# Graph stages of a two-layer network: complement keys, earlier first picks, narrower near sums, the maximum by TensorE, own exponentials moved

**Profile.** One profiled execution on the slowest core, in us unless ns is written; L12 is line 12 of the kernel. 1 busy time (PEld: TensorE's weight loads), 2 busy tenths in 40 slices (PEclk: granted clock), 3 DMA queues, 4 the chain that ended last, 5 costly groups with the idle time before them and its releaser, 6 DMA issues. The chain is left out here.

```text
span 6053.9 us, 62938 instructions
## 1 busy us (share of the span) xinstructions
PE 4724.3 (78%) x18620; PEld 2892.3 (48%) x18620; DVE 4448.6 (73%) x7105; ACT 2636.4 (44%) x4207; POOL 3469.5 (57%) x2221
## 2 busy tenths in 40 slices
PE   5788888888888888707997799917746299959997
PEld 2233333333333333405665688804533176748886
DVE  5988888888888887767887434466876888863444
ACT  5566666666666664504443222213324144422321
POOL 4888888888888887007884244420000388722444
PEclk7788888888888888858998899958877699979998
DMA  1011111111111110440010234442127000102444
GB/s 54 35 43 39 39 42 39 39 39 39 42 39 42 42 42 28 160 47 5 5 5 10 58 108 128 121 153 71 50 94 151 3 5 5 5 26 73 129 128 135
DMA packets 225608, 350.19 MB, mean 58 GB/s; under 512 B 80640, under 2 KB 130816, under 8 KB 222992
## 3 DMA queue, kind: packets, MB, share of 16 engines
q1 hardware_dynamic: 168976, 235.25, 13.1%
q0 software_dynamic: 56320, 111.36, 7.6%
HBM read 254.22 MB, written 92.27 MB: 57 GB/s over the span
## 5 line engine op out<-in xcount | busy, mean ns | idle before, releaser
L676 DVE TENSOR_TENSOR_SCAN mamba_hb<-mamba_dA,mamba_state,mamba_bank 128x512 f32<-128x512 f32 x1024 | 1255.3, 1268 | 71.3 <-ACT mamba_dA L560 16.5
L1492 PE MATMUL g_edges_near_sum<-g_edges_rhs,g_edges_lo 128*128 128x320 f32 x2816 | 845.2, 452 | 277.0 <-ACT g_edges_lo L1347 217.3
L1492 PEld LDWEIGHTS g_edges_near_sum<-g_edges_rhs,g_edges_lo 128*128 128x128 f32 x2816 | 538.9, 198 | 481.8 <-ACT g_edges_lo L1347 218.3
L258 POOL TENSOR_TENSOR mamba_hc_hi<-mamba_hb,mamba_c_ring 128x1024 f32<-128x1024 f32 x256 | 603.1, 2356 | 253.9 <-DVE mamba_hb L676 253.9
L672 DVE TENSOR_TENSOR mamba_bank<-mamba_dtu,mamba_bank 128x1024 f32<-128x1024 f32 x512 | 628.3, 1227 | 102.5 <-POOL mamba_hc_hi L258 31.0
L560 ACT ACTIVATE mamba_dA<-mamba_dt,mamba_a_neg 128x512 f32<-128x512 f32 x1024 | 654.8, 711 | 4.1 <-POOL mamba_dt L238 3.0
L376 PE MATMUL mamba_bank<-mamba_hc_lo,mamba_ident 128*128 128x512 f32 x1024 | 588.0, 703 | 59.2 <-POOL mamba_hc_lo L254 59.2
L1669 POOL DMA_INDIRECT g_experts_xg<-g_rows,g_experts_ids x304 | 307.7, 1012 | 562.6 <-PE g_experts_bank L1726 437.6
L262 POOL TENSOR_TENSOR mamba_y_hi<-mamba_y_hi,mamba_hc_hi 128x1024 f32<-128x1024 f32 x256 | 601.7, 2350 | 20.2
L254 POOL TENSOR_TENSOR mamba_hc_lo<-mamba_hb,mamba_c_ring 128x1024 f32<-128x1024 f32 x256 | 601.8, 2351 | 4.0 <-DVE mamba_hb L676 4.0
L1313 POOL DMA_INDIRECT g_edges_rows_g<-g_table,g_edges_ends x352 | 416.3, 1183 | 269.9 <-DVE g_edges_lo_i L1438 163.2
(11 more groups left out here) (375 smaller groups left out, 7912.4 us busy)
## 6 DMA issues: line engine op xcount, KB each, us to landing
mamba_c_ring<-mamba_c_rows SPq DMA_DIRECT2D x128, 512.0 KB, 3.7
g_slots<-g_experts_yo SPq DMA_DIRECT2D x152, 256.0 KB, 2.1
g_features_xt<-x SPq DMA_DIRECT2D x32, 512.0 KB, 5.1
g_features_ends<-in_L_ffn_edge_index SPq DMA_DIRECT2D x32, 512.0 KB, 4.0
g_rows<-g_features_by_token POOLq DMA_DIRECT2D x32, 512.0 KB, 5.8
g_experts_xt<-x SPq DMA_DIRECT2D x32, 512.0 KB, 5.1
kernels_mask<-in_L_conv_mask SPq DMA_DIRECT2D x12, 768.0 KB, 8.1
mamba_xt<-in_x SPq DMA_DIRECT2D x16, 512.0 KB, 3.8
```

The costliest lines, as they stand in the source:

```text
L258: pool.tensor_tensor(hc_hi[:], hb[:, n % 2, HM:MB], c, ALU.mult).then_inc(hhi_s, 1)
L676: dve.tensor_tensor_scan(out=hb[:, n % 2, m], data0=dA[:, n % 2, m], data1=bank[:, DBU + m % 2], initial=state[:, b, n, m:m + 1], op0=ALU. ...
L1492: mm = pe.matmul(near_sum[:, j, 0:NHI * TW], lo[:, q % BUFS, j * P:(j + 1) * P], rhs[:, q % BUFS].rearrange("p n c -> p (n c)"), start=Fal ...
```

**Timings so far.**

| stretch | what runs | length | PE | DVE | ACT | POOL | granted PE clock |
|---|---|---|---|---|---|---|---|
| 2440 to 2587 | features, keys | 147 | 117.36 | 118.99 | 92.08 | 12.36 | 0.85 |
| 2587 to 2636 | end of features to first pick | 49 | 0.15 | 0.17 | 0.15 | 2.38 | 0.50 |
| 2636 to 2749 | picks, near rounds, first gathers | 113 | 4.84 | 93.98 | 2.69 | 23.99 | 0.50 |
| 2749 to 3296 | loop over the columns | 547 | 517.17 | 452.06 | 247.08 | 403.66 | 0.96 |
| 3296 to 3315 | end of edges to experts | 19 | 0.00 | 4.57 | 0.63 | 2.79 | 0.61 |

**Task.**

```python
h = (x_flat @ W_gat).reshape(M, HEADS, NUM_EXPERTS)          # HEADS 4, NUM_EXPERTS 4
src = concatenate([edge_index[0], loops]); dst = concatenate([edge_index[1], loops])
e = leaky_relu((h * att_src).sum(-1)[src] + (h * att_dst).sum(-1)[dst], 0.2)
ee = exp(e - segment_max(e, dst)[dst])
alpha = ee / (segment_sum(ee, dst)[dst] + 1e-16)
agg = segment_sum(h[src] * alpha[:, :, None], dst, M) + b_gat
scores = layernorm(agg).reshape(M, HEADS, NUM_EXPERTS).mean(1)
topk_s, topk_i = top_k(scores, 2)                            # then two of four experts per token
```

**Change tried.**

- Keys: the near key is built from the complement of dst (0xFFFF xor dst) instead of dst, the far key is 65535 - dst; the tests of dst against M are dropped, and edges with dst >= M stay in the lists with smaller keys. A list has overflowed if its last slot holds a key at or above that of dst = M - 1.
- The first picks (2 rounds over 32 chunks) run on VectorE at the end of the features phase; the maximum over all partitions is by TensorE (a transpose, a reduction, a product) instead of a GpSimd all-reduce; the constant numbers (iota) are made once, in the features phase. The load of the table's last row moves to the edges phase.
- The near rounds are decoded in two parts, after 3 and after 22 rounds.
- Keys now come in ascending order of dst, so column q has its edges around a known dst; `rhs` and the products cover only the blocks of `window(q)` (of 16 blocks with 20 columns each). An edge outside is put in the list of what is left over.
- The exponentials of the own edges and of the last row are computed in the edges phase instead of at the start of the experts phase.

```diff
 def keys(s, i, b):
-    dve.tensor_scalar(packed[:], dst, 13, 0x40000000, ALU.logical_shift_left, ALU.bitwise_or)
-    dve.tensor_scalar(src_m[:], src, float(M - 1), None, ALU.is_lt)
-    dve.tensor_scalar(dst_1[:], dst, 1.0, None, ALU.add)
-    dve.tensor_tensor(packed[:], packed[:], src, ALU.bitwise_or)
-    dve.scalar_tensor_tensor(out=src_m[:], in0=dst, scalar=float(M), in1=src_m[:], op0=ALU.is_lt, op1=ALU.mult)
-    dve.scalar_tensor_tensor(out=dst_1[:], in0=dst_1[:], scalar=float(M + 1), in1=dst_1[:], op0=ALU.is_lt, op1=ALU.mult)
-    dve.scalar_tensor_tensor(out=far_key[:, here], in0=src, scalar=float(M - 1), in1=dst_1[:], op0=ALU.is_ge, op1=ALU.mult)
-    dve.tensor_tensor(near_key[:, here], packed[:].bitcast(F32), src_m[:], ALU.mult)
+    dve.tensor_scalar(packed[:], dst, 0xFFFF, 13, ALU.bitwise_xor, ALU.logical_shift_left)
+    dve.tensor_scalar(flip[:], dst, -1.0, 65535.0, ALU.mult, ALU.add)
+    dve.tensor_tensor(packed[:], packed[:], src, ALU.bitwise_or)
+    dve.scalar_tensor_tensor(out=far_key[:, here], in0=src, scalar=float(M - 1), in1=flip[:], op0=ALU.is_ge, op1=ALU.mult)
+    dve.scalar_tensor_tensor(out=near_key[:, here], in0=src, scalar=float(M - 1), in1=packed[:].bitcast(F32), op0=ALU.is_lt, op1=ALU.mult)
...
# features, end
-    pool.partition_all_reduce(g.top[:], part_top[:], P, bass.bass_isa.ReduceOp.max)
-    sp.dma_start(g.last[:], g.table[M - 1:M, :].to_broadcast([P, TW]))
+    pool.iota(g.num[:], pattern=[[1, LO]], base=0, channel_multiplier=0)        # at its start
+    pe.transpose(mean_b[0:HEADS, 0, 0:P], part_top[:], ident[:])
+    pe.matmul(mean_b[:, 1, 0:HEADS], top_row[:].to_broadcast([HEADS, P]), ident[0:HEADS, 0:HEADS], start=True, stop=True)
+    take_largest(dve, near_key[:, 0:EC], picks, PICK_CHUNK, PICK_ROUNDS, pick_max, pick_cleared, top_of_all)
+    dve.tensor_copy(g.top[:], mean_b[:, 1, 0:HEADS])
...
# edges
+    sp.dma_start(g.last[:], g.table[M - 1:M, :].to_broadcast([P, TW]))
-    pool.iota(iota_i[:], pattern=[[1, LO]], base=0, channel_multiplier=0)
-    pool.partition_all_reduce(any_full[:], full[:], P, bass.bass_isa.ReduceOp.max)
+    def window(q):
+        middle, step = (q + 1) ** 0.5, M // NEAR_MEAN          # NEAR_MEAN 128, step 64
+        return (min(NHI - 1, int(step * max(0.0, middle - 2.6) ** 2) // LO), min(NHI, int(step * (middle + 2.6) ** 2) // LO + 1))
-    dve.scalar_tensor_tensor(out=rhs[:, q % BUFS], in0=spread(iota_f[:, 0:NHI], TW), ...)
+    dve.scalar_tensor_tensor(out=rhs[:, q % BUFS, h0:h1], in0=spread(iota_f[:, h0:h1], TW), ...)
-    pe.matmul(near_sum[:, j, 0:NHI * TW], lo[:, q % BUFS, j * P:(j + 1) * P], rhs[:, q % BUFS], ...)
+    pe.matmul(near_sum[:, j, h0 * TW:h1 * TW], lo[:, q % BUFS, j * P:(j + 1) * P], rhs[:, q % BUFS, h0:h1], ...)
-    take_largest(dve, near_key[:, 0:EC], picks, PICK_CHUNK, PICK_ROUNDS, pick_max, pick_cleared)
-    take_largest(dve, near_key[:, EC:EC + PICKS], near_taken, PICKS, NEAR_ROUNDS, near_max, near_cleared)
-    dve.tensor_scalar(ends[:, 0], bits, M - 1, None, ALU.bitwise_and)
...
+    for part in range(len(PARTS)):                             # PARTS = ((0, 3), (3, NEAR_ROUNDS))
+        take_near(part)
+        decode(part)
...
+                        if k == 0 and c == 9:
+                            own_logits()
+                        if k == GROUPS - 2 and c == 9:
+                            outside()
...
# experts, start
-    act.activation(logits[:, 0:2], logits[:, 0:2], ACT.Exp)    # with six VectorE operations before it
-    pool.iota(num_i[:], ...)                                   # and three more
-    pool.tensor_tensor(by_head(last_far[:]), last, per_head(far), ALU.mult)
+    dve.tensor_tensor(by_head(last_far[:]), last, per_head(far), ALU.mult)
```

More of the change, by code:

```diff
@@ L751 @@
 NEAR_COLS = 8 * NEAR_ROUNDS
+NEAR_MEAN = EDGES // P * M // (16 * 4096) * M // (16 * 4096)
 GROUPS = 16
@@ L817, in features_phase @@
         ends = sb("ends", [P, 2, 2, KEY_CHUNK], I32)
-        packed, src_m, dst_1 = sb("packed", [P, KEY_CHUNK], I32), sb("src_m", [P, KEY_CHUNK]), sb("dst_1", [P, KEY_CHUNK])
+        packed, flip = sb("packed", [P, KEY_CHUNK], I32), sb("flip", [P, KEY_CHUNK])
+        top_row = sb("top_row", [HEADS, 1])
+        picks = near_key[:, EC:EC + PICKS].rearrange("p (c s) -> p c s", c=EC // PICK_CHUNK)
         ends_in = [sem("ends_in0"), sem("ends_in1")]
-        packed_s, clamped_s, near_s, far_s = (sem(n) for n in ("packed", "clamped", "near", "far"))
+        packed_s, joined_s, near_s, far_s = (sem(n) for n in ("packed", "joined", "near", "far"))
+        pick_max, pick_cleared, turned_top, row_top, all_top = (sem(n) for n in ("pick_max", "pick_cleared", "turned_top", "row_top", "all_top"))
         edges = w["edge_index"].rearrange("e (p n) -> p e n", p=P)
@@ L825, in features_phase @@
         mean, cent, sqd, var, lns, rst, tn_s = (sem(n) for n in ("mean", "cent", "sqd", "var", "lns", "rst", "tn"))
-        hp_s, h_s, prod_s, a_s, top_s, all_top, tabled, last_s = (sem(n) for n in ("hp", "h", "prod", "a", "top", "all_top", "tabled", "last"))
+        hp_s, h_s, prod_s, a_s, top_s, tabled = (sem(n) for n in ("hp", "h", "prod", "a", "top", "tabled"))
         with nc.Block() as block:
@@ L907, in _ @@
                 features_of(LAST, 1)
+                pe.wait_ge(top_s, 1)
+                pe.transpose(mean_b[0:HEADS, 0, 0:P], part_top[:], ident[:]).then_inc(turned_top, 1)
+                pe.wait_ge(row_top, 1)
+                pe.matmul(mean_b[:, 1, 0:HEADS], top_row[:].to_broadcast([HEADS, P]), ident[0:HEADS, 0:HEADS], start=True, stop=True).then_inc(turned_top, 1)
             @block.scalar
@@ L1011, in _, with top_of_all, take_largest @@
                 dve.tensor_reduce(part_top[:], g.h[:, :, HC:TW].rearrange("p n c -> p c n"), AX.X, ALU.max).then_inc(top_s, 1)
-def take_largest(dve, keys, taken, chunk, rounds, max_s, cleared_s):
+                def top_of_all():
+                    dve.wait_ge(turned_top, 1)
+                    dve.tensor_reduce(top_row[:], mean_b[0:HEADS, 0, 0:P], AX.X, ALU.max).then_inc(row_top, 1)
+                dve.wait_ge(near_s, B * TI + 2)
+                take_largest(dve, near_key[:, 0:EC], picks, PICK_CHUNK, PICK_ROUNDS, pick_max, pick_cleared, top_of_all)
+                dve.wait_ge(turned_top, 2)
+                dve.tensor_copy(g.top[:], mean_b[:, 1, 0:HEADS]).then_inc(all_top, 1)
+                dve.wait_ge(all_top, 1)
+def take_largest(dve, keys, taken, chunk, rounds, max_s, cleared_s, between=None):
     n = keys.shape[1] // chunk
@@ L1021, in take_largest @@
             dve.max(taken[:, c, 8 * r:8 * r + 8], keys[:, c * chunk:(c + 1) * chunk]).then_inc(max_s, 1)
+        if between is not None and r == 0:
+            between()
         for c in range(n):
@@ L1062 @@
 REST_SEMS = ("setup", "n_max", "n_cleared", "f_max", "f_cleared", "last_slot", "any_last", "more", "node", "f_field", "f_field_b", "f_lo", "f_hi",
-             "f_summed", "count", "field", "field_f", "hi_m", "rows", "dsts", "logit", "lrelu", "diff", "weight", "val", "lo", "rhs",
+             "f_summed", "count", "field", "rows", "dsts", "logit", "lrelu", "diff", "weight", "val", "lo", "rhs",
              "summed", "agg")
@@ L1136, in vector_program @@
             dve.tensor_tensor(g.count[:], g.count[:], far_bank[:], ALU.add).then_inc(count_s, 1)
[L1138 to L1144, removed]
+            dve.wait_ge(field_s, 5)
+            dve.tensor_copy(lo_f[:], lo_i[:]).then_inc(field_s, 1)
+            dve.tensor_copy(hi_f[:], hi_i[:]).then_inc(field_s, 1)
             dve.wait_ge(rows_s, 16 * REST_COLS)
@@ L1260, in edges_phase @@
         field_b = sb("field_b", [P, 2, 2, FAR_GROUP], BF16)
-        iota_i, iota_f = sb("iota_i", [P, LO], I32), sb("iota_f", [P, LO])
+        iota_f = sb("iota_f", [P, LO])
         iota_wide = sb("iota_wide", [P, 1, P, FAR_IN], BF16)
-        one, minus_one = sb("one", [P, 1]), sb("minus_one", [P, 1])
-        zero, zero_b = sb("zero", [P, 512]), sb("zero_b", [P, P], BF16)
+        one, ends_at = sb("one", [P, 1]), sb("ends_at", [P, 1])
+        zero_b = sb("zero_b", [P, NHI * TW], BF16)
+        loop, far, bound_n = (g.logits[:, k] for k in range(3))
         rows_g, dst_g = sb("rows_g", [P, NEAR_COLS, TW]), sb("dst_g", [P, NEAR_COLS, HEADS])
@@ L1271, in edges_phase @@
         far_lo, far_hi = sb("far_lo", [P, 2, FAR_OUT, P, FAR_IN], BF16), sb("far_hi", [P, 2, FAR_OUT, NB, FAR_IN], BF16)
-        full, any_full = sb("full", [P, 3]), sb("any_full", [P, 3])
-        near_sum, far_sum = ps("near_sum", [P, LO_BLOCKS, 512]), ps("far_sum", [P, NB])
+        full, flags = sb("full", [P, 4]), sb("flags", [P, 2])
+        near_sum, far_sum, any_full = ps("near_sum", [P, LO_BLOCKS, 512]), ps("far_sum", [P, NB]), ps("any_full", [P, 512])
         setup, pick_max, pick_cleared, near_max, near_cleared, far_max, far_cleared = (
             sem(n) for n in ("setup", "pick_max", "pick_cleared", "near_max", "near_cleared", "far_max", "far_cleared"))
```

(86 more changed lines are left out.)

164 lines of the change are left out of this document (71 added, 93 removed).

**Outcome.** The edit saved 3.9% of the run time.

The kernel after takes 5820.64 us (median of four runs, 5815.38 to 5825.24), against 6055.01 us before (four runs). The ratio is 0.9613, with a 95% interval of 0.9601 to 0.9626: 234 us less, where 215 us less had been forecast.

The account below looks back on a forecast made before the run. Bound by stage: VectorE for keys and picks, an idle chip between, then a TensorE-busy loop becoming GpSimd-bound. 68 + 15 + 14 + 9 = 106 us a layer, 212 in all, 5841 us; predicted 5838 us, range 5795 to 5885.

Parts of the forecast that it names:

- The gap between the phases: Between features and edges phases: picks fill VectorE's idle gap, first gather at about 2649 instead of 2717.40, 68 us a layer.
- that change of phase: Between the features and edges phases: the phase change stays, by estimate 8 us.
- The keys: Features phase: VectorE's key operations shrink about 1.8 us in each of 16 steps, 15 us a layer gained.
- it catches about half: Keys stage: TensorE, busy 117 of 147 us, takes back about half of VectorE's saving, leaving 15 us.
- The loop: Graph block's loop: becomes bound by GpSimd's gathers, keeps about 561 of 575 us, its tail being faster: 14 us.
- The rival: Edge loop: TensorE or VectorE sets it, not gathers; reopened windows then cost 30 us a layer or more; no chance given.
- The experts' start: Start of experts: the some 10 us wait for its exponential goes, one product of about 1 us is added: 9 us.
- The way to a slower time: Graph block: outside edge or full list runs the leftovers phase, 450 us in one layer, about 6290 us; slower chance 0.03.

**Why the prediction was right, and where it missed.**

The main cause of the 234 us is that the indirect gathers of the graph block begin about 100 us earlier in each of the two layers, out of 119 us gained in layer 0; their own run hardly changed (534 us before, 533 us after). They start earlier through four things. The first three were each taken back alone in the kernel after; the fourth is what is left:

- The picks of the largest keys (46 us of VectorE) moved to the end of the features phase, where they run beside the stores of the tables. Put back, they cost 32 us a layer (5876.7 us, ratio to before 0.9718, against 0.9613 for the kernel after).
- The picked keys are decoded after 3 of 22 rounds, so the first gather need not wait for the other 19. Decoded once at the end, the kernel took 5879.3 us, 29 us a layer more. The forecast had counted this within its 68 us.
- The keys need less of VectorE, by three operations, 1.8 us together, in each of 16 steps. With three such operations added again the kernel took 5860.6 us, 23 us a layer more.
- The maximum and the constant numbers no longer pass through GpSimd between the phases. With the picks put back, the gap ahead of the edges phase is still 16.4 us shorter than before the change. With the 30.0 us of the picks and the 29.2 us of the decoding in the traces, that makes up 75.7 of the 76.1 us gained there. It is argued from the timelines, as no run put the GpSimd operations back alone, and what they waited for there is left open.

Point by point:

**The gap between the phases: 68 us forecast, 76.1 us measured.** The mechanism held. The first gather came 53.5 us after the last row store, where the forecast had 61 us (2649 less 2588). The edges phase began 2 us behind the picks, and the forecast had put 8 us on that change of phase.

**The keys: 15 us forecast, 24.5 us measured.** This is the step that missed. The forecast let TensorE, busy 117 of the 147 us of the stage, take back half of what VectorE saved: "it catches about half". TensorE was no second bound. Its busy time fell to 106 us for the same instructions once VectorE got faster, as the granted clock rose from 0.85 to 0.93 in that stretch, and it went up again to 120 us at 0.84 with the three operations put back. Busy time at a low granted clock is partly the result of waiting, and can't be held against a gain as if it were fixed work. The term of 15 us, half of 16 steps of 1.8 us, was too small for that reason: VectorE's work on the keys fell by 27 us (eight groups of 75.5 us before, five of 48.4 us after, as the two cheap ones that stayed took 0.47 and 0.52 us instead of 0.42 us), and the stage got 24.5 us shorter.

**The loop: 14 us forecast, 7.7 us measured.** That the gathers would bound it, and the narrower products bring next to nothing, was right in kind. With the windows opened again the kernel took 5838.5 us, 12 us a layer more, though TensorE was then busy 513 us in the loop and not 402 us. With half of the gathers left out, and VectorE's work unchanged, it took 5660.8 us, 77 us a layer less. The rival, that TensorE or VectorE set the loop, falls with these two runs. The size was off in the stretch after the last gather, which was to give nearly all of the 14 us: with products of 40 or 60 columns instead of 320 it got shorter by 6.5 us only. TensorE was busy 33 of its 38 us, at a granted clock of 0.50 where it had been 1.00; with the windows opened again it was 0.96. That the lower clock took the rest of the gain is argued from these rows, as no run held the clock and the widths apart. In the loop ahead of the stretch TensorE had idled 125 us, against 29 us before the change, but waiting is not the whole of it: with the far one-hots left out TensorE was busy 34.7 of the last 36 us, with half of the gathers left out 37.8 of the last 38 us, and the granted clock was 0.50 throughout both.

The Trainium skill, "TensorE: Matmul & The Clock Gate", section "Part 1: The HAM clock gate", says that a gate on the array's clock is set by how busy TensorE has been of late. The trace agrees where TensorE waited more (0.78 over the loop, and 0.96 before the change), but in these last stretches the clock stayed at its lower level while the profile shows TensorE busy. The measurement decides: with narrow products, the busy share alone does not tell the level.

**The experts' start: 9 us forecast, 11.1 us measured.** VectorE's product with the counts now starts 6.8 us after the flag is written, and started 17.6 us after it. This too is read from the timelines; no run put the exponentials back alone.

**The way to a slower time**, a run of the phase for leftovers, did not come about: the experts phase begins 6.7 us after the flag, and began 7.5 us after it.

The stretches of layer 0 sum to 119 us gained where 106 us were forecast: keys, gap and experts gave 9, 8 and 2 us more, the loop 6 us less. In the medians that is 5820.6 us against a forecast of 5838 us.

Why the gathers take 533 us was shown too. 352 of them at the pace of an undisturbed one (1.25 us from start to start) would take 440 us. With the bf16 far one-hots of VectorE left out, the gathers took 446 us and the kernel 5637.7 us, 175 us less in all. That also frees VectorE, but the gathers stayed 0.3 us apart, and it is their mean that fell, from 1.21 to 0.96 us. A gather that began while VectorE wrote a pair of them ended 0.2 or 0.8 us after the pair; one that had begun before the pair was not held. The 16 that took over 1.05 us with no far one-hot beside them had all begun within a float32 write of `rhs` and ended 0.8 us after it, so a float32 write can hold a gather too. It holds it more briefly: an `rhs` takes 0.3 us on average, and a pair of far one-hots 1.8 us.

The Trainium skill, "SBUF — State Buffer", section "Who interferes with whom", has a port pair that VectorE and GpSimd share and lock for whole instructions: a VectorE operation with two SBUF inputs, as these one-hots are, contends with GpSimd instructions that read SBUF. The same section infers that such an operation does not hold up the writing of DMA descriptors, which needs the write side of the pair. The trace differs from that: 206 gathers issued by GpSimd in the kernel after began within such a pair and ended 0.2 to 1.05 us after it, and the measurement decides. Whether it is this pair that held them, and which side of it, no run here can show.

**What to carry to other kernels.**

Find the queue that runs without a pause through a stage (here gathers, 0.3 us apart for 534 us) before shortening the busiest engine: starting it 29 us earlier was worth 29 us, and taking 112 us from TensorE beside it was worth 10 to 12 us. Then look at what slows that queue, here one-hots on another engine that cost it 87 us a layer. And read a busy time together with the granted clock over it: TensorE's 117 us shrank to 106 us without any change to its work.

**What the runs showed of the hardware.**

An indirect gather issued by GpSimd takes 0.94 to 1.03 us beside most of VectorE's work (387 of the 403 that overlapped no far one-hot; the longest took 1.24 us). Begun within a pair of bf16 comparisons of 2048 and 1024 columns it took up to 2.2 us and ended 0.2 or 0.8 us after the pair. Begun 0.1 to 0.9 us before the pair, it took 0.94 to 1.02 us.

Fewer columns in TensorE's products did not shorten them in proportion: the near products of the loop fell by 27% (408.1 to 299.1 us) with, by an estimate from the windows in the diff, 52% fewer columns. Two things show in the traces. The granted clock over the loop went from 0.96 to 0.78. And at the higher level a product of 320 columns took 0.43 us, one of 160 columns 0.30 us, and those of 80 and of 120 columns 0.28 us both (medians); at the lower level 80 columns took 0.42 us.
